# Attention's stores and loads moved from ScalarE's queue to SyncE's, spread over units, and the sums inverted one iteration later

**Profiler page.** The page is one execution under the profiler, slowest core; times in us unless marked ns, Lnnn a source line. Parts: engine busy times, 40 slices in busy tenths (PEclk is TensorE's granted clock), DMA queues, the critical chain, the costliest instruction groups (busy, mean ns, idle before and its releaser), DMA issues. The chain is left out here.

```text
span 1168.6 us, 20683 instructions
## 1 busy us (share of the span) xinstructions
PE 833.9 (71%) x6848; PEld 643.7 (55%) x6849; DVE 584.6 (50%) x1379; ACT 420.4 (36%) x1162; POOL 286.3 (24%) x294
## 2 busy tenths in 40 slices
PE   1205656767969979989695656368999999961980
PEld 1203433546757758767574555335777777751980
DVE  4795541353534535545364666444555555571441
ACT  1003321244535535445343444233444444420340
POOL 0007347730101101111056777000000000006344
PEclk9556877978989989989897888777999999975895
DMA  2913227454566575676625242150000000001112
GB/s 64 405 65 108 72 84 194 109 164 112 185 196 209 160 204 184 184 208 190 171 83 136 82 123 87 38 211 0 2 0 0 0 0 0 1 1 54 47 46 72
DMA packets 87603, 124.14 MB, mean 106 GB/s; under 512 B 17752, under 2 KB 61408, under 8 KB 85984
## 3 DMA queue, kind: packets, MB, share of 16 engines
q1 hardware_dynamic: 56864, 70.38, 18.4%
q10 hardware_dynamic: 23488, 38.02, 11.8%
q0 software_dynamic: 7168, 14.69, 4.3%
HBM read 72.45 MB, written 50.59 MB: 105 GB/s over the span
## 5 line engine op out<-in xcount | busy, mean ns | idle before, releaser
L347 POOL DMA_INDIRECT xs<-ln_xn,l_row x96 | 93.4, 973 | 120.4 <-POOLq L172 64.5
L950 ACT ACTIVATE attn_sm<-attn_sm,attn_neg 128x128 f32<-128x128 f32 x256 | 99.4, 391 | 51.5 <-DVE attn_neg L1040 51.4
L1009 POOL TENSOR_TENSOR attn_sm<-attn_sm,attn_rc 128x512 f32<-128x512 f32 x34 | 35.3, 1039 | 315.4 <-DVE attn_rc L1044 315.4
L996 POOL DMA_INDIRECT ln_xn<-ys,l_row x96 | 94.9, 988 | 36.4 <-issue 23.9
L1499 POOL DMA_INDIRECT xs<-all_xn,all_slot x16 | 15.7, 978 | 290.7 <-DVE all_xn L1549 286.2
L1336 ACT ACTIVATE mla_prob<-mla_ps_s 128x768 f32<-128x768 f32 x64 | 51.9, 811 | 78.1 <-PE mla_ps_s L1256 78.1
L1269 PE MATMUL mla_ps_o<-mla_prob,mla_vpad 128*128 128x256 f32 x256 | 77.5, 385 | 0.0
L823 PE MATMUL attn_ps_a<-attn_we,attn_hT 64*128 64x128 f32 x320 | 51.9, 309 | 23.2 <-ACT attn_xT L670 16.8
L823 PEld LDWEIGHTS attn_ps_a<-attn_we,attn_hT 64*128 64x128 f32 x320 | 38.3, 196 | 41.3 <-ACT attn_xT L670 18.7
L1038 DVE TENSOR_TENSOR attn_sm<-attn_ps_s,l_masks 128x512 f32<-128x512 f32 x64 | 43.8, 684 | 30.4 <-PE attn_ps_s L840 30.4
L1377 DVE TENSOR_REDUCE mla_neg<-mla_ps_s 128x2 f32<-128x256 f32 x64 | 27.2, 425 | 60.3 <-PE mla_ps_s L1238 59.7
(11 more groups left out here) (323 smaller groups left out, 2041.0 us busy)
## 6 DMA issues: line engine op xcount, KB each, us to landing
attn_we<-in_picked SPq DMA_DIRECT2D x160, 128.0 KB, 2.3
vrows<-attn_vb ACTq DMA_DIRECT2D x64, 192.0 KB, 4.6
attn_v2s<-vrows ACTq DMA_DIRECT2D x16, 768.0 KB, 4.6
xs<-route_zeros SPq DMA_DIRECT2D x10, 1024.0 KB, 16.0
attn_xg<-xs SPq DMA_DIRECT2D x40, 256.0 KB, 3.4
ys<-attn_yg SPq DMA_DIRECT2D x40, 256.0 KB, 2.4
all_pack<-in_pack SPq DMA_DIRECT2D x1, 4120.0 KB
attn_v2l<-vloc ACTq DMA_DIRECT2D x32, 128.0 KB, 5.0
```

What stands on the lines that cost most here:

```text
L347: pool.indirect_dma_start(out=xs, out_offset=bass.IndirectOffsetOnAxis(ap=row[:, q:q + 1], axis=0), in_=xn[:, q // PICKS, :], in_offset=No ...
L950: last = nc.scalar.activation(sm[n % 4][:, j, :], sm[n % 4][:, j, :], ACT.Exp, bias=neg[n % 4][:, j:j + 1], accum_out=tot[n % 4][:, j:j + 1])
L996: pool.indirect_dma_start(out=back[:, q % NT, :], out_offset=None, in_=ys, in_offset=bass.IndirectOffsetOnAxis(ap=row[:, n * K + k:n * K + ...
```

**Timings so far.**

| what | us |
|---|---|
| time, median of 3 runs | 1172.77 (1170.64 to 1173.68) |
| the profiled execution's own time | 1170.39 |
| its span | 1168.6 |
| busy in the span: PE / DVE / ACT / POOL | 833.9 / 584.6 / 420.4 / 286.3 |
| 182 to 222 us: PE / DVE / ACT / POOL busy | 30.89 / 12.62 / 10.84 / 30.39 |
| 222 to 262 us | 22.50 / 17.19 / 12.46 / 18.49 |
| 262 to 597 us | 285.53 / 156.88 / 154.60 / 35.37 |
| 597 to 725 us | 84.61 / 82.14 / 58.75 / 92.33 |
| PE's wait for the prepared constants at the block's start | 6.1 |
| ScalarE's burst of 8 mixed stores at 221.45 us | 8.77 |
| SyncE's loads of one group's weights at 506.69 us, then a store and a load | 3.62, 0.37, 0.33 |
| first TensorE turning of picked rows | starts at 260.87 |

**Task.**

```python
x = L0_attn_x
xn = _layernorm(x, axis=-1)
x = x + _L0_attn_ref(xn, ...) + _L0_ffn_ref(xn, ...)
xn = _layernorm(x, axis=-1)
x = x + _L1_attn_ref(xn, ...) + _L1_ffn_ref(xn, ...)

# _L0_attn_ref
dots = jnp.einsum('bnie,bnje->bnij', blq, blk)                 # local heads, 3 buckets around
dots = jnp.where(bq_k[:, :, None, :] == -1.0, neg, dots)
attn = jax.nn.softmax(dots, axis=-1)
local_out = jnp.einsum('bnij,bnje->bnie', attn, blv).reshape(b, lh, t, dh)
R = jax.nn.relu(jnp.einsum('bud,bdv->buv', feats, W))          # other heads: buckets mixed
R = jax.nn.softmax(R, axis=-1)
bk_r = jnp.einsum('buv,bvtd->butd', R, bk)
bv_r = jnp.einsum('buv,bvtd->butd', R, bv)
bk2 = jnp.concatenate([bk_r, bk], axis=2)
bv2 = jnp.concatenate([bv_r, bv], axis=2)
dots2 = jnp.einsum('buie,buje->buij', bq, bk2) * dh ** (-0.5)
attn2 = jax.nn.softmax(dots2, axis=-1)
sink_out = jnp.einsum('buij,buje->buie', attn2, bv2).reshape(b, sh, t, dh)
return out @ w_out + b_out

# _L0_ffn_ref: 6 of 64 experts a token, and a shared one
shared = jax.nn.silu(x @ sg_w.T) * (x @ su_w.T) @ sd_w.T
h = jax.nn.silu(jnp.einsum('th,eih->eti', x, eg_w)) * jnp.einsum('th,eih->eti', x, eu_w)
routed = jnp.einsum('eti,ehi,te->th', h, ed_w, comb)
```

**Patch.** The value DMAs go from ScalarE's program to SyncE's: the stores of a pair in parts of three over the three units after their last copy, the loads one unit later than before; those of pair 0 ahead of the wait for the scatters. The loads of picked rows after the first two go from SyncE to ScalarE. VectorE inverts the sums of unit n-1, not n, in iteration n. ScalarE copies the turned weights ahead of its exponentials. The scaling of wq goes to GpSimd's program in `bucket_mix`, the shared expert's weights load in `route`, "vmix" comes later in the plan of pairs 1 to 3, and two waits for `prepared` are dropped or put behind the first pieces.

```diff
 def bucket_mix(...):
         @block.gpsimd
         def _(pool):
+            nc.gpsimd.tensor_scalar(wq[:, 4 * DH:], wq[:, 4 * DH:], DH ** -0.5, None, ALU.mult)
             send(pool, range(0, 30))
...
 def shared_expert(...):
-        @block.sync
-        def _(sp):
-            for dst, src in zip(w, weights):
-                sp.dma_start(dst[:], src).then_inc(loaded, 16)
...
-            pe.wait_ge(loaded, 48)
...
-            work += [("k", 2), ("k", 3), ("turn", 0), ("k", 4), ("turn", 1), ("kmix", 0), ("vmix", 0), ("k", 5), ("turn", 2), ("kmix", 1), ("vmix", 1),
-                     ("k", 6), ("vmix", 2), ("turn", 3), ("kmix", 2), ("vmix", 3), ("k", 7), ("vmix", 4), ("turn", 4), ("kmix", 3), ("vmix", 5),
-                     ("k", 0), ("turn", 5), ("kmix", 4), ("k", 1), ("kmix", 5)]
+            work += [("k", 2), ("k", 3), ("turn", 0), ("k", 4), ("turn", 1), ("kmix", 0), ("k", 5), ("turn", 2), ("kmix", 1), ("k", 6), ("turn", 3), ("kmix", 2),
+                     ("vmix", 0), ("vmix", 1), ("k", 7), ("vmix", 2), ("turn", 4), ("vmix", 3), ("kmix", 3), ("vmix", 4), ("k", 0), ("vmix", 5),
+                     ("turn", 5), ("kmix", 4), ("k", 1), ("kmix", 5)]
...
+    unit_of = {w: n - 1 for n, part in enumerate(plan) for w in part}
...
+        def moves(eng, n):
+
+            for bp in range(1, BP):
+                later = n - unit_of[("v", bp, W - 1, 1)] - 1
+                if 0 <= later < 3:
+                    store_own(eng, bp, range(3 * later, 3 * later + 3))
+                later = n - unit_of[("vmix", bp, SP_ - 1)] - 1
+                if 0 <= later < 3:
+                    store_mixed(eng, bp, range(3 * later, min(3 * later + 3, GR)))
+                if bp + 1 < BP and n == unit_of[("kmix", bp, SP_ - 1)] + 1:
+                    load_mix(eng, bp + 1)
+            if n % 4 == 3 and n >= 7 and (n + 1) // 4 < UNITS // 4:
+                load_values(eng, (n + 1) // 4)
+
         @block.sync
         def _(sp):
...
+            load_mix(sp, 0)
+            sp.wait_ge(prepared, 1)
+            for bp in range(BP):
+                sp.dma_start(vloc_v[bp, 0:HALO], zero[:]).then_inc(pads_stored, 16)
+                sp.dma_start(vloc_v[bp, HALO + PT:], zero[:]).then_inc(pads_stored, 16)
+            store_own(sp, 0, range(GR + 1))
             for g in range(3):
                 load_expert(g)
+            store_mixed(sp, 0, range(GR))
+            sp.wait_ge(pads_stored, 16 * 2 * BP)
+            load_mix(sp, 1)
+            load_values(sp, 0)
+            load_values(sp, 1)
             sp.wait_ge(scattered, 16 * NT * K)
-            load_rows(0)
-            load_rows(1)
+            load_rows(sp, 0)
+            load_rows(sp, 1)
             for n in range(UNITS):
+                moves(sp, n)
                 for w in plan[n + 1]:
-                    if w[0] == "xt" and w[1] + 2 < GROUPS:
-                        load_rows(w[1] + 2)
                     if w[0] == "dn" and w[2] == 1:
...
         @block.tensor
-            pe.wait_ge(prepared, 1)
             for w in plan[0]:
                 piece(w)
+            pe.wait_ge(prepared, 1)
...
         @block.scalar
                         take(nc.scalar.copy, w).then_inc(out_act, 1)
+                    if w[0] == "xt" and w[1] + 2 < GROUPS:
+                        load_rows(act, w[1] + 2)
...
+            pieces_out(plan[0])
             for n in range(UNITS + LAG):
                 now = plan[n + 1] if n < UNITS else []
                 pieces_out(now[:len(now) // 2])
+                if n >= LAG and turned_by_act(n - LAG):
+                    take_turned(act, nc.scalar.copy, n - LAG)
                 if n < UNITS:
                     exp(n)
-                if 0 < n <= UNITS:
-                    moves(n - 1)
-                if n >= LAG and turned_by_act(n - LAG):
-                    take_turned(act, nc.scalar.copy, n - LAG)
                 pieces_out(now[len(now) // 2:])
...
         @block.gpsimd
-            nc.gpsimd.tensor_scalar(wq[:, LW:], wq[:, LW:], DH ** -0.5, None, ALU.mult)
             nc.gpsimd.memset(zero[:], 0.0).then_inc(prepared, 1)
             send(pool, range(42, NT * K))
...
         @block.vector
-            dve.wait_ge(prepared, 1)
             pieces_out(plan[0])
...
-                if n < UNITS:
-                    invert(n)
+                if 0 < n <= UNITS:
+                    invert(n - 1)
                 pieces_out(now[len(now) // 2:])
```

**Outcome.** Run time went down by 4.6%.

The kernel with the change takes 1118.7 us (median of 4 runs, 1118.23 to 1119.22) against 1173.2 before: a ratio of 0.9539, 95% interval 0.9522 to 0.9555, 55 us less. The span of the profiled execution went from 1168.6 to 1117.4 us. The page after: the span, the busy time of the engines and the DMA queues (packets, MB, share).

What follows compares the result with a forecast made beforehand. TensorE bounds the block up to the gathers, GpSimd's 96 gathers from unit 40; 12 + 36 + 7 = 55 us, less about 5 for late SyncE: 1172.8 - 50 = 1123 us, 1106 to 1143 in 8 cases of 10.

Steps and rivals of the forecast that it cites:

- Bursts on ScalarE stop TensorE: Attention block: copies queued behind eight or nine value stores stop TensorE seven times, 58.1 us; five waits, 36.3, go nearly whole.
- The start of the expert work is bound by the scatters: Before unit 5: picked rows load only after all 96 scatters, so their first turning moves from 260.9 to perhaps 249, 12 us.
- the 28 us' three parts: Before unit 5: waits of 9.1 and 12.7 us and 6.1 us at the start until constants were prepared; 12 us gained.
- the 6.1 us at the block's start: Start of the attention block: TensorE's 6.1 us until the constants were prepared, claimed to go.
- the stop of 12.7 us: Before unit 5: TensorE's 12.7 us wait for a ScalarE copy behind a burst of value stores, claimed to go.
- Less about 5 us for SyncE being late with expert weights: Attention block: about 5 us taken off the summed gain of 55 us because SyncE would issue expert weights late.
- The earlier inversion wait is idle time of VectorE, not of TensorE, and is worth little by itself: VectorE's wait at the inversion: claimed to idle VectorE only, so removing it alone gains little; no size given.
- GpSimd's gathers as the pace of the last stage: From unit 40: 96 gathers set the pace, 94.9 us busy, 23.9 issue, 12.5 waiting for VectorE, of which 7 gained.
- The way it would end slower: SyncE's extra 3.3 us a unit delays weights or values in all 33 units: 99 us lost, some 1217 us; slower: 0.03.

**Why the prediction was right, and which of its steps were wrong.**

**The main cause.** Two things in the kernel before held up different stages. Up to unit 40 ScalarE issued a pair's 9 and 8 value stores in one go, 8.8 us for 8, and copies that TensorE needed stood behind them; from unit 40 on VectorE waited in every unit for ScalarE's exponentials. The change takes both away. With only the bursts put back the kernel took 1138.5 us instead of 1118.7, and the stretch to unit 40 335 us instead of 317. With only the late inversion put into the kernel before it took 1145.5 us instead of 1172.9, and the gather stage (from unit 40 on) 128 us instead of 146. The effects overlap: all but the late inversion also comes to 1123.1 us. The first 13.5 us of the gain lie ahead of both, where the expert work begins sooner; no run takes these apart.

**Bursts on ScalarE stop TensorE: right.** Five stops between the first turning of picked rows and unit 40, 36.3 us in sum, are gone after the change. What mattered is the burst, not the engine that issues: with the stores on ScalarE in threes the kernel took 1120.6 us, the same as with them on SyncE. The Trainium skill, in "DMA: Bandwidth & Descriptors", section "Issuing engines are not separate DMA queues", says that initiating DMAs on several engines saves only the sequencer's time to initiate them, usually small beside the DMA itself. This trace agrees that the issuing time is what was saved, about 1.1 us a store and eight or nine stores in a row; but it was not small here, for the issuing engine also makes the copies that TensorE waits for.

**The start of the expert work is bound by the scatters: right.** The prediction let the first turning of picked rows move by 12 us out of 28 that were to be had; it moved by 13.5, and TensorE stood 8.5 us waiting for the rows. The last of the 54 scatters (the prediction counted 55) starts at 242.3 us, before at 245.2: 3 us earlier where 5 were forecast. Two of the 28 us' three parts did not go, though. Of the 6.1 us at the block's start 4.7 stayed idle (TensorE began the block 4.9 us sooner, 3.5 of it because the shared expert ahead of it ended sooner). Of the stop of 12.7 us, 11.9 returned as a wait for the stores of pair 0 to land. By the trace this cost nothing, as TensorE had to wait for the rows after it anyway.

**"Less about 5 us for SyncE being late with expert weights": the term that was mis-sized.** The waits of TensorE for weights rose from 2.1 to 22.1 us, 20 instead of 5. So the stretch to unit 40 gave 22.3 us where 36 - 5 = 31 were forecast: 36.3 us of stops went, 20.0 us of waits for weights came, other waits fell by 3.1 us and TensorE's busy time by 3.0. SyncE was late, as the prediction had it. In one such place after the change (timeline of PE, of SP, and of PE again):

```profile
332.65 0.71 PE L876 MATMUL attn_ps_a<-attn_we,attn_hT 64*128 64x128 f32 x4
```

```profile
328.61 3.97 SPq L792 DMA_DIRECT2D attn_we<-in_picked  x4
332.69 0.37 SPq L796 DMA_DIRECT2D ys<-attn_yg  x1
333.15 2.63 SPq L749 DMA_DIRECT2D vrows<-attn_vb  x3
335.88 1.18 SPq L736 DMA_DIRECT2D attn_mixp<-mix  x1
337.88 3.66 SPq L792 DMA_DIRECT2D attn_we<-in_picked  x4
```

```profile
344.25 2.04 PE L867 MATMUL attn_ps_a<-attn_we,attn_xT 128*128 128x128 f32 x8 [4.86 <-DMA attn_we<-in_picked]
```

The first row ends the use of a weight buffer: from 333.4 us on it is free. SyncE first issues three value stores and a load for the mixing, and begins the four loads into that buffer at 337.9 us, 4.5 us later. They are issued until 341.5 us and land at 344.1, and TensorE has waited 4.86 us. Six of the nine waits, 17.8 of the 22.1 us, follow loads that SyncE began 2.6 to 10.8 us after their buffer was free; before, no load in this stretch began more than 3.0 us after. The stores are only a part of it: with them on ScalarE in threes 17.7 us of such waits were left, the longest behind 10.0 us in which SyncE waited, ahead of its value loads, for stores to land. The old stops had also hidden lateness: with the stores on ScalarE in bursts, so with the stops, only 6.5 us of such waits were left. With a fourth buffer the waits for weights vanish and the kernel takes 1105.2 us, so about 14 us of the gain were lost in them. SyncE is as late there, up to 13.9 us after a buffer is free; the extra group in hand covers it. No run takes all value DMAs off SyncE with three buffers kept, so what punctual loads alone would be worth is not shown.

The Trainium skill, in "Perfetto Trace Analysis", section "DMA Optimizations", says that balancing DMAs over the issuing engines may help where an issuing engine looks busy with slices. SyncE does look so in the rows above, but moving its stores alone brought nothing (1120.6 us), as its value loads and their waits stayed; the deeper buffering did (1105.2 us).

**"The earlier inversion wait is idle time of VectorE, not of TensorE, and is worth little by itself": wrong.** By itself, in the kernel before, taking this wait away is worth 27.4 us. The prediction took GpSimd's gathers as the pace of the last stage, four of them in 5.0 us. But VectorE's own unit, with 1.7 us of waiting in it, took 4.99 us as well. So whenever VectorE fell behind, as at 636 us behind ScalarE's burst of 8 stores, it could not catch up; it held GpSimd up once for 7.5 us, and the block ended 18 us after the last gather was issued. With the bursts gone and the wait kept GpSimd was not held up, but the block still ended 17.2 us after the last gather. Without the wait a unit can take 3.2 us, VectorE follows the gathers, and with the change the block ends 7.5 us after the last one. The stage gained 15.6 us where 7 were forecast.

**The sum.** 12 + 31 + 7 = 50 us were forecast; 13.5 + 22.3 + 15.6 = 51.4 us came in the traces. That the time was right is in part luck: two errors of about 9 us cancel. The way it would end slower, SyncE falling behind by 3 us in each of 33 units, named the right engine; it fell behind in some units only, and TensorE's added wait is 20 us, a fifth of the feared 99.

**What stays open.** How the 3.5 and 4.8 us that the late inversion gains ahead of unit 40 in the kernel before come about was not tried, nor what each small part (the order of the mixing, wq's scaling, the dropped waits) is worth.

**What to carry to other kernels.**

An engine that both copies for TensorE and issues DMAs should issue them a few at a time: three stores of about 1.1 us in a unit cost nothing that could be measured, eight or nine in a row stopped TensorE for 4 to 9 us each time. When stops of the main engine are removed, look at each load that starts only when a buffer is free, and at what stands ahead of it, waits included, in the program of the engine that issues it; here a fourth buffer was worth as much again as a quarter of the change. And an idle wait can matter on an engine that is not the bottleneck, if that engine's round, wait included, is as long as the bottleneck's: it can then never catch up. Here VectorE's unit of 4.99 us, 1.7 of it waiting, stood beside GpSimd's 5.0, and without the wait the stage was 17.6 us shorter.

**What the runs showed that was not expected.**

Moving the loads of the expert weights to the front of SyncE's unit made the kernel 18 us slower than the change (1136.5 us), since the stores of the experts' sums then stood behind the value DMAs and ScalarE waited 36.8 us for the buffers: in a queue that issues in program order, what is moved ahead is paid for by what falls behind. The mean granted clock of TensorE in the stretch to unit 40 rose from 0.93 to 0.96 of full speed with fewer stops, and nearly the same matmuls (2802 and 2796 records) were busy 3 us less there, 286.5 instead of 289.4.
